# Running sums of a linear-attention block in plain fp32 instead of fp32r high and low halves

## The chip, the cores and the metric

The kernel runs on 1 core of one Trainium2 chip. The metric is device time of one execution in microseconds (us); several runs are given by their median. The engines are named as in the profile: PE is TensorE's matmul, PEld its weight load, DVE is VectorE, ACT is ScalarE, POOL is GpSimd, SP is SyncE.

## The reference

One transformer-like block over x of shape 4 x 512 x 128, all in fp32 (cut to what matters here):

```python
q, k, v = proj(Wq), proj(Wk), proj(Wv)            # 16 heads of 8
q, k = rope(q), rope(k)
qk = einsum('bhtd,bhsd->bhts', q, k) / sqrt(8) * decay   # decay: gamma_h ** (t - s), 0 for s > t
out = einsum('bhts,bhsd->bhtd', qk, v)
out = group_norm(out) * gn_weight + gn_bias       # over the 8 of a head
x = layernorm(x + out @ Wo.T)
h = bitlinear(x, w_fc) + gate * (x @ v.T @ fast_b.T @ u.T)
x = layernorm(x + bitlinear(relu(h) ** 2, w_proj))
```

## The kernel before

The 2048 tokens are cut into 16 tiles of 128 tokens, 4 tiles per sequence. The decay is folded into q and k (they are multiplied by powers of gamma), so that attention is a plain causal sum: for every token, head, value column e and key column d the kernel needs the sum of k[d] * v[e] over all earlier tokens. Group norm's mean is folded into V's weights, which leaves 7 value columns of a head instead of 8. One tile therefore has 16 x 7 x 8 = 896 products per token. GpSimd writes them (`outer`, line 324) into one of three buffers `kv`. TensorE sums them over the tokens of the tile with one triangular matrix of ones (`running_sums`, lines 850 to 858) into two PSUM banks: the first 9 heads, 504 columns, into `bank_cum[0]`, the other 7 heads, 392 columns, into `bank_cum[1]`. VectorE multiplies the sums with q (`times_q`, line 640) and adds over d (`sum_d`, line 649). What earlier tiles of the same sequence contribute goes through a small state matrix (`add_state`, line 870; `inter`, line 864).

From tile 3 on (`t_split = TPB - 1`), the first 504 columns are not multiplied as fp32. ScalarE copies them into `kv_hi`, a tensor of type fp32r (`split_high`, line 414); GpSimd subtracts this from `kv` and writes the rest into `kv_lo`, also fp32r (`split_low`, line 332); TensorE multiplies both, one after the other, into the same bank (lines 850 and 852), with an fp32r copy of the triangle, `tri_r`, that VectorE writes once at the start (line 758). The other 392 columns, and all columns of tiles 0 to 2, are multiplied as fp32 (line 858). In the profile an fp32 matmul leaves two records, one fp32r matmul leaves one.

The order is written out by hand, as a software pipeline. The program of each engine walks over 16 slots; in slot s an engine works on stages of several tiles. TensorE, in this order: the projection of tile s+2 (line 820), the transpose of q of tile s (839), the running sums of tile s (850 to 858), the transpose of the group-normed output `og_n` of tile s-2 (`o_transpose`, 879), the transpose of `x1` of tile s-3 (887), `inter` and `add_state` of tile s, the second feed-forward matmul of tile s-4 (`project_hidden`, 928), the output projection of tile s-2 (895, 897), the first feed-forward matmul of tile s-3 (`hidden`, 917). The first tile of a sequence has no `inter` and no q transpose, the last one no `add_state`; slots 14 and 15 have no projection left. GpSimd, in slot s: the rotary sum (309) of tile s+2, `split_low` of tile s+1, `outer` of tile s+2, the group-norm scaling of tile s-1 that writes `og_n` (339), the last scaling of tile s-4 (352). ScalarE, in slot s: the copy of transposed q (399), the square for group norm (418), the square of the relu (482) of tile s-4, `split_high` of tile s+1, the copies of the two transposes (446, 452), `inter_out` (407), the row squares (436), the roots (430), the relu (476), the first layer norm's scaling (468). Engines wait for each other by counting semaphores. After slot 15 a tail finishes tiles 12 to 15.

Of the kernel before, what the change touches and what calls it, by code (L numbers as in the profile page):

```python
# [35 lines left out]
P = 128  # L36
TPB = T // P
NT = B * TPB
# [5 lines left out]
KV = CV * DH  # L44
# [4 lines left out]
HALF = H_FIRST * DE * DH  # L49
# [28 lines left out]
def build(nc, x_t, w_qk, w_v_centre, w_o_norm, w_ffn, small, consts, out):  # L78
    f32 = mybir.dt.float32
    f32r = mybir.dt.float32r  # L80
    ALU = mybir.AluOpType
    ACT = mybir.ActivationFunctionType
# [3 lines left out]
    with ctx:  # L86
        def sb(name, shape, dtype=f32):
            return ctx.enter_context(nc.sbuf_tensor(name, shape, dtype))

        def bank(name):  # L90
            return ctx.enter_context(nc.psum_tensor(name, [P, 512], f32))

        def sem(name):
            return ctx.enter_context(nc.semaphore(name))
# [7 lines left out]
        tri, row_centre = masks_sb[:, 0:P], masks_sb[:, P:2 * P]  # L102
# [38 lines left out]
        vhat = sb("vhat", [P, 3, CV])  # L141
        kv = sb("kv", [P, 3, KV])

        kv_hi = sb("kv_hi", [P, 2, HALF], f32r)
        kv_lo = sb("kv_lo", [P, 2, HALF], f32r)
        tri_r = sb("tri_r", [P, P], f32r)

        prod = sb("prod", [P, 2, CV * (DH + 1)])
        qT = sb("qT", [C, 2, P])
        state = sb("state", [C, 2, CV])  # L150
# [22 lines left out]
        bank_cum = [bank("bank_cum0"), bank("bank_cum1")]  # L173
# [8 lines left out]
        ld_tri, ld_masks = sem("ld_tri"), sem("ld_masks")  # L182
# [15 lines left out]
        s_rot, s_vhat, s_qk, s_kv = sem("s_rot"), sem("s_vhat"), sem("s_qk"), sem("s_kv")  # L198
        s_cum, s_prod, s_o = sem("s_cum"), sem("s_prod"), sem("s_o")
        s_qT_ps, s_qT, s_inter_ps, s_inter = sem("s_qT_ps"), sem("s_qT"), sem("s_inter_ps"), sem("s_inter")  # L200
        s_state_ps, s_state = sem("s_state_ps"), sem("s_state")
        s_tri, s_kv_first = sem("s_tri"), sem("s_kv_first")
        s_hi, s_lo = sem("s_hi"), sem("s_lo")
        s_ogsq, s_hsq, s_ogn = sem("s_ogsq"), sem("s_hsq"), sem("s_ogn")
        s_oT_ps, s_oT, s_y_ps = sem("s_oT_ps"), sem("s_oT"), sem("s_y_ps")
        s_sd, s_rstd = sem("s_sd"), sem("s_rstd")
# [10 lines left out]
        def earlier(t):  # L217

            return (t // TPB) * (TPB - 1) + min(t % TPB + 1, TPB - 1)

        t_split = TPB - 1

        def splits(t):

            return max(t - t_split + 1, 0)

        def heads(ap):
            return ap.rearrange("p (h d) -> p h d", d=DH)
# [69 lines left out]
        @block.gpsimd  # L298
        def _(pool):
            nc.gpsimd.memset(eps_sb[:, :], EPS).then_inc(s_eps, 1)  # L300
            nc.gpsimd.memset(oT[:, :], 1.0).then_inc(s_ones, 1)

            def rotary_sum(t):
                pool.wait_ge(s_rot, t + 1)
                if t >= 3:
                    pool.wait_ge(s_prod, 2 * (t - 2))
                    pool.wait_ge(s_qT_ps, later(t - 3))
                    pool.wait_ge(s_state_ps, earlier(t - 3))
                nc.gpsimd.tensor_tensor(out=qk[:, t % 3, :], in0=rot_c[:, t % 2, :], in1=rot_s[:, t % 2, :],  # L309
                                        op=ALU.add).then_inc(s_qk, 1)  # L310

            def outer(t):

                h0 = H_FIRST if t == 0 else 0
                pool.wait_ge(s_qk, t + 1)
                pool.wait_ge(s_vhat, t + 1)
                if t >= 3:
                    pool.wait_ge(s_cum, 2 * (t - 2))
                if splits(t - 3):
                    pool.wait_ge(s_lo, splits(t - 3))  # L320
                i, shape = t % 3, [P, H - h0, DE, DH]
                k_b = heads(qk[:, i, C + h0 * DH:2 * C]).unsqueeze(2).to_broadcast(shape)
                v_b = v_heads(vhat[:, i, h0 * DE:CV]).unsqueeze(3).to_broadcast(shape)
                nc.gpsimd.tensor_tensor(out=kv[:, i, h0 * DE * DH:KV].rearrange("p (h e d) -> p h e d", h=H - h0, e=DE),  # L324
                                        in0=k_b, in1=v_b, op=ALU.mult).then_inc(s_kv, 1)

            def split_low(t):

                pool.wait_ge(s_hi, splits(t))
                if t >= t_split + 2:  # L330
                    pool.wait_ge(s_cum, 2 * (t - 2) + 1)
                nc.gpsimd.tensor_tensor(out=kv_lo[:, t % 2, :], in0=kv[:, t % 3, 0:HALF],  # L332
                                        in1=kv_hi[:, t % 2, :].bitcast(f32), op=ALU.subtract).then_inc(s_lo, 1)

            def group_norm_scale(t):
                pool.wait_ge(s_rstd, rstd_count(t, 1))
                if t >= 1:
                    pool.wait_ge(s_oT_ps, t)
                nc.gpsimd.tensor_tensor(out=v_heads(og_n[:, :]), in0=v_heads(o_sb[:, t % TPB, :]),  # L339
                                        in1=head_rstd(t).unsqueeze(2).to_broadcast([P, H, DE]),  # L340
                                        op=ALU.mult).then_inc(s_ogn, 1)

            def layer_norm_2_scale(t):
                if t < ta:
                    pool.wait_ge(s_rstd, rstd_count(t, 4))
                    rstd = rstds[:, t % 2, H + 1:H + 2]
                else:
                    pool.wait_ge(s_rrstd[1], t - ta + 1)
                    rstd = row_rstd[:, 1, t % 4:t % 4 + 1]
                if t >= 4:  # L350
                    pool.wait_ge(stored[t % 4], 16 * (t // 4))
                nc.gpsimd.tensor_tensor(out=x2[:, t % 4, :], in0=z[:, t % 4, :],  # L352
                                        in1=rstd.to_broadcast([P, C]),
                                        op=ALU.mult).then_inc(s_x2, 1)

            rotary_sum(0)
            outer(0)
            rotary_sum(1)
            outer(1)
            for s, t1, t2, t3, t4 in slots():  # L360
                if s + 2 < NT:
                    rotary_sum(s + 2)
                if t_split <= s + 1 < NT:
                    split_low(s + 1)
                if s + 2 < NT:
                    outer(s + 2)
                if t1 is not None:
                    group_norm_scale(t1)
                if s == 1:
                    pool.wait_ge(s_wproj, 2)  # L370
                    nc.gpsimd.tensor_tensor(out=proj_tern[:, :], in0=proj_above[:, :], in1=proj_below[:, :],
                                            op=ALU.subtract).then_inc(s_tern_proj, 1)
                    pool.wait_ge(s_wfc, 2)
                    nc.gpsimd.tensor_tensor(out=fc_tern[:, :, :], in0=fc_above[:, :, :], in1=fc_below[:, :, :],
                                            op=ALU.subtract).then_inc(s_tern_fc, 1)
                if t4 is not None:
                    layer_norm_2_scale(t4)
            for t in (ta, tb, tc):
                layer_norm_2_scale(t)
# [3 lines left out]
        def _(act):  # L383
# [17 lines left out]
            def inter_out(t):  # L401
# [3 lines left out]
                    act.wait_ge(s_o, t - 1)  # L405
                dst = prod[:, t % 2, :].rearrange("p (g d) -> p g d", d=DH + 1)[:, :, DH:DH + 1]
                act.activation(dst, bank_tr[:, 2 * P:2 * P + CV].unsqueeze(2), ACT.Copy).then_inc(s_inter, 1)  # L407

            def split_high(t):

                act.wait_ge(s_kv, t + 1)
                if t >= t_split + 2:
                    act.wait_ge(s_cum, 2 * (t - 2) + 1)
                act.activation(kv_hi[:, t % 2, :], kv[:, t % 3, 0:HALF], ACT.Copy).then_inc(s_hi, 1)  # L414

            def group_norm_square(t):
                act.wait_ge(s_o, t + 1)
# [120 lines left out]
            for s, t1, t2, t3, t4 in slots():  # L538
# [7 lines left out]
                if s == 1:  # L546
                    spread_scales(MH, MH + 1)
                    proj_marks(0)
                if t_split <= s + 1 < NT:
                    split_high(s + 1)  # L550
                if t2 is not None:
                    oT_out(t2)
                if t3 is not None:
# [50 lines left out]
        def _(dve):  # L604
# [149 lines left out]
            rotary(0)  # L754
            outer_first()
            rotary(1)
            dve.wait_ge(ld_tri, 16)
            nc.vector.tensor_copy(tri_r[:, :], tri).then_inc(s_tri, 1)
            dve.wait_ge(ld_masks, 16)
            for s, t1, t2, t3, t4 in slots():  # L760
                if s == 0:
# [47 lines left out]
        def _(pe):  # L809
# [31 lines left out]
            def running_sums(t, n):  # L841

                if t >= 1:
                    pe.wait_ge(s_prod, 2 * (t - 1) + n + 1)
                if n == 0 and t >= t_split:
                    pe.wait_ge(s_hi, splits(t))
                    pe.matmul(bank_cum[0][:, 0:HALF], tri_r[:, :], kv_hi[:, t % 2, :], start=True, stop=False)  # L850
                    pe.wait_ge(s_lo, splits(t))
                    pe.matmul(bank_cum[0][:, 0:HALF], tri_r[:, :], kv_lo[:, t % 2, :], start=False, stop=True).then_inc(s_cum, 1)
                else:
                    if n == 0 and t == 0:
                        pe.wait_ge(s_kv_first, 1)
                    else:
                        pe.wait_ge(s_kv, t + 1)
                    pe.matmul(bank_cum[n][:, 0:KV - HALF if n else HALF], tri,  # L858
                              kv[:, t % 3, n * HALF:KV if n else HALF], start=True, stop=True).then_inc(s_cum, 1)

            def inter(t):
                pe.wait_ge(s_qT, later(t))
# [200 lines left out]
```

## Time and profile before

| what | value |
|---|---|
| median of 3 runs | 100.23 us (99.02 to 101.01) |
| the profiled execution's own time | 98.53 us |
| its span, first to last instruction | 96.7 us |
| of it slots 3 to 15, TensorE | 23.3 to 82.9 us |
| the tail behind slot 15 | 82.9 to 96.7 us |

The span is what the profile's rows cover; 1.8 us of the execution's own time lie around it. A record of a matmul is drawn longer than the time by which it holds up the next one, since matmuls are pipelined: the end is modelled, and records overlap. What a matmul costs the engine is read from one start to the next start.

### The profile page before, as it was taken

What the parts mean: (1) busy time and instruction counts of PE and PEld (TensorE: products, weight loads), DVE (VectorE), ACT (ScalarE), POOL (GpSimd) and SP (SyncE); (2) the same over time, 40 slices, a digit from 0 to 9 for tenths busy, and PEclk for the clock granted to TensorE, in tenths of its full rate; (3) what the DMA queues carried; (4) which work ended last, traced back from release to release, by engine and by line L of the source; (5) the groups of instructions that cost most, each with busy time, mean ns of one, the idle gap of its engine ahead of it and who ended that gap; (6) DMA issues with size and microseconds to landing.
All of it is one profiled execution on the core that took longest, in us unless ns stands there. A gap on an engine that the chain in (4) does not pass through costs nothing. (4 is left out here: it accounts for less than half of the span.)

```text
span 96.7 us, 2171 instructions
## 1 busy us (share of the span) xinstructions
PE 88.2 (91%) x564; PEld 71.1 (74%) x564; DVE 70.9 (73%) x185; ACT 66.6 (69%) x246; POOL 68.6 (71%) x83
## 2 busy tenths in 40 slices
PE   5979999789899999999999999999999999789840
PEld 5745548368487887979797979797888878579840
DVE  0058949993968979798889797979788596756631
ACT  0420697955886878687959695969596976966860
POOL 1039965899999989898999899999989542100130
PEclk9999999999999999999999999999999999999999
DMA  1999900000000000100000100000000000000021
GB/s 47 280 259 389 359 19 0 0 0 7 3 3 0 0 27 0 37 0 27 0 27 0 31 8 26 12 19 21 7 27 7 27 3 27 0 27 0 0 61 54
DMA packets 4507, 4.45 MB, mean 46 GB/s; under 512 B 512, under 2 KB 3456, under 8 KB 4496
## 3 DMA queue, kind: packets, MB, share of 16 engines
q1 hardware_dynamic: 3744, 3.70, 12.0%
q10 hardware_dynamic: 752, 0.62, 2.0%
q8 instruction: 5, 0.08, 0.4%
q14 instruction: 6, 0.05, 0.2%
HBM read 3.27 MB, written 1.05 MB: 45 GB/s over the span
## 5 line engine op out<-in xcount | busy, mean ns | idle before, releaser
L324 POOL TENSOR_TENSOR kv<-qk,vhat 128x896 f32<-128x896 f32 (+1 forms) x16 | 27.3, 1708 | 0.5 <-DVE vhat L626 0.3
L640 DVE TENSOR_TENSOR prod<-bank_cum,qk 128x504 f32<-128x504 f32 (+1 forms) x32 | 19.7, 615 | 0.4 <-PE bank_cum L858 0.4
L649 DVE TENSOR_REDUCE o_sb<-prod 128x112 f32<-128x1008 f32 (+1 forms) x16 | 18.7, 1166 | 0.8 <-ACT prod L407 0.7
L332 POOL TENSOR_TENSOR kv_lo<-kv,kv_hi 128x504 fp32r<-128x504 f32 x13 | 16.4, 1264 | 2.9 <-ACT kv_hi L414 2.8
L309 POOL TENSOR_TENSOR qk<-rot_c,rot_s 128x256 f32<-128x256 f32 x16 | 11.8, 735 | 7.6 <-DVE rot_s L615 7.1
L858 PE MATMUL bank_cum<-kv,masks_sb 128*128 128x392 f32 (+1 forms) x38 | 15.9, 509 | 0.0
L917 PE MATMUL bank_h<-x1T,w1T 128*128 128x128 f32 x108 | 14.4, 276 | 0.0
L917 PEld LDWEIGHTS bank_h<-x1T,w1T 128*128 128x128 f32 x108 | 13.2, 192 | 0.0
L928 PE MATMUL bank_qkv<-w2T,r 128*128 128x128 f32 x96 | 13.0, 279 | 0.2 <-ACT r L482 0.2
L928 PEld LDWEIGHTS bank_qkv<-w2T,r 128*128 128x128 f32 x96 | 11.7, 192 | 0.5 <-ACT r L482 0.4
L820 PE MATMUL bank_qkv<-wqkvT,xT 128*128 128x368 f32 x30 | 11.9, 478 | 0.0
L436 ACT ACTIVATE squares<-bank_y 128x128 f32<-128x128 f32 x14 | 3.9, 277 | 11.4 <-PE bank_y L897 11.4
L613 DVE TENSOR_TENSOR rot_c<-bank_qkv,tables_sb 128x256 f32<-128x256 f32 x16 | 6.7, 418 | 5.0 <-DMA tables_sb<-in_consts 4.2
L482 ACT ACTIVATE r<-relu 128x512 f32<-128x512 f32 (+1 forms) x16 | 9.4, 589 | 0.1
L858 PEld LDWEIGHTS bank_cum<-kv,masks_sb 128*128 128x128 f32 x38 | 6.9, 189 | 2.5 <-issue 1.1
L339 POOL TENSOR_TENSOR og_n<-o_sb,rstds 128x112 f32<-128x112 f32 x15 | 6.0, 399 | 3.2 <-DVE rstds L677 3.2
L476 ACT ACTIVATE relu<-bank_h 128x512 f32<-128x512 f32 (+1 forms) x14 | 7.9, 565 | 0.4 <-PE bank_h L917 0.2
L414 ACT ACTIVATE kv_hi<-kv 128x504 fp32r<-128x504 f32 x13 | 8.1, 623 | 0.0
L700 DVE TENSOR_TENSOR z<-bank_qkv,x 128x128 f32<-128x128 f32 x12 | 3.5, 291 | 6.2 <-PE bank_qkv L928 6.2
L352 POOL TENSOR_TENSOR x<-z,row_rstd 128x128 f32<-128x128 f32 x3 | 1.2, 398 | 8.8 <-DVE row_rstd L682 8.8
L677 DVE RECIPROCAL rstds<-sds 128x18 f32<-128x18 f32 (+3 forms) x17 | 4.4, 257 | 3.5 <-ACT sds L430 2.8
L895 PE MATMUL bank_y<-masks_sb,xT 128*128 128x128 f32 x32 | 6.3, 279 | 0.7 <-DVE x L718 0.7
(120 smaller groups left out, 199.1 us busy)
## 6 DMA issues: line engine op xcount, KB each, us to landing
tables_sb<-in_consts SPq DMA_DIRECT2D x4, 264.0 KB, 5.6
out_x<-x SPq DMA_DIRECT2D x16, 64.0 KB, 1.5
xT<-in_x_t SPq DMA_DIRECT2D x3, 256.0 KB, 7.8
ffn_in<-in_w_ffn SPq DMA_DIRECT2D x1, 512.0 KB, 7.5
xT<-in_x_t SPq DMA_DIRECT2D x2, 128.0 KB, 4.5
wqkvT<-in_w_qk ACTq DMA_DIRECT2D x1, 128.0 KB, 3.3
masks_sb<-in_consts ACTq DMA_DIRECT2D x1, 128.0 KB, 5.0
w_vc_sb<-in_w_v_centre ACTq DMA_DIRECT2D x1, 120.0 KB, 4.1
```

Of the source, the lines that this page charges most:

```text
L309: nc.gpsimd.tensor_tensor(out=qk[:, t % 3, :], in0=rot_c[:, t % 2, :], in1=rot_s[:, t % 2, :], op=ALU.add).then_inc(s_qk, 1)
L324: nc.gpsimd.tensor_tensor(out=kv[:, i, h0 * DE * DH:KV].rearrange("p (h e d) -> p h e d", h=H - h0, e=DE), in0=k_b, in1=v_b, op=ALU.mult). ...
L332: nc.gpsimd.tensor_tensor(out=kv_lo[:, t % 2, :], in0=kv[:, t % 3, 0:HALF], in1=kv_hi[:, t % 2, :].bitcast(f32), op=ALU.subtract).then_inc ...
L414: act.activation(kv_hi[:, t % 2, :], kv[:, t % 3, 0:HALF], ACT.Copy).then_inc(s_hi, 1)
L476: act.activation(relu[:, 0:n], hidden_bank(t)[:, 0:n], ACT.Relu).then_inc(s_relu, 1)
L482: act.activation(r2[:, t % 2, 0:n], relu[:, 0:n], ACT.Square).then_inc(s_r2, 1)
L640: nc.vector.tensor_tensor(out=dst, in0=sums, in1=q_b, op=ALU.mult).then_inc(s_prod, 1)
L649: nc.vector.tensor_reduce(out=o_sb[:, j, :], in_=groups(t)[:, :, 0:DH + (j >= 1)], axis=AX.X, op=ALU.add).then_inc(s_o, 1)
L820: pe.matmul(bank_qkv[:, 0:2 * C + CV], xT[:, t, :], wqkvT[:, :], start=True, stop=True).then_inc(s_qkv_ps, 1)
L858: pe.matmul(bank_cum[n][:, 0:KV - HALF if n else HALF], tri, kv[:, t % 3, n * HALF:KV if n else HALF], start=True, stop=True).then_inc(s_c ...
L917: last = pe.matmul(hidden_place(t, m), w1T[:, m * P:(m + 1) * P], x1T[:, t % 2, :], start=True, stop=True)
L928: last = pe.matmul(ffn_place(t), r2[:, t % 2, m * P:(m + 1) * P], w2T[:, m, :], start=(m == 0), stop=(m == MH - 1))
```

## The change

The halves go. The running sums of all tiles are multiplied as fp32, straight from `kv`, with the fp32 triangle. ScalarE's 13 copies (line 414), GpSimd's 13 subtractions (line 332) and VectorE's one cast (line 758) are taken out, with their semaphores and the waits on them. On TensorE 13 pairs of fp32r matmuls become 13 fp32 matmuls of the same 504 columns. Nothing else is touched. The core of the diff:

```diff
-        kv_hi = sb("kv_hi", [P, 2, HALF], f32r)
-        kv_lo = sb("kv_lo", [P, 2, HALF], f32r)
-        tri_r = sb("tri_r", [P, P], f32r)
...
             def outer(t):
...
                 if t >= 3:
                     pool.wait_ge(s_cum, 2 * (t - 2))
-                if splits(t - 3):
-                    pool.wait_ge(s_lo, splits(t - 3))
...
-            def split_low(t):
-
-                pool.wait_ge(s_hi, splits(t))
-                if t >= t_split + 2:
-                    pool.wait_ge(s_cum, 2 * (t - 2) + 1)
-                nc.gpsimd.tensor_tensor(out=kv_lo[:, t % 2, :], in0=kv[:, t % 3, 0:HALF],
-                                        in1=kv_hi[:, t % 2, :].bitcast(f32), op=ALU.subtract).then_inc(s_lo, 1)
...
                 if s + 2 < NT:
                     rotary_sum(s + 2)
-                if t_split <= s + 1 < NT:
-                    split_low(s + 1)
                 if s + 2 < NT:
                     outer(s + 2)
...
-            def split_high(t):
-
-                act.wait_ge(s_kv, t + 1)
-                if t >= t_split + 2:
-                    act.wait_ge(s_cum, 2 * (t - 2) + 1)
-                act.activation(kv_hi[:, t % 2, :], kv[:, t % 3, 0:HALF], ACT.Copy).then_inc(s_hi, 1)
...
-                if t_split <= s + 1 < NT:
-                    split_high(s + 1)
...
-            dve.wait_ge(ld_tri, 16)
-            nc.vector.tensor_copy(tri_r[:, :], tri).then_inc(s_tri, 1)
             dve.wait_ge(ld_masks, 16)
...
                 if t >= 1:
                     pe.wait_ge(s_prod, 2 * (t - 1) + n + 1)
-                if n == 0 and t >= t_split:
-                    pe.wait_ge(s_hi, splits(t))
-                    pe.matmul(bank_cum[0][:, 0:HALF], tri_r[:, :], kv_hi[:, t % 2, :], start=True, stop=False)
-                    pe.wait_ge(s_lo, splits(t))
-                    pe.matmul(bank_cum[0][:, 0:HALF], tri_r[:, :], kv_lo[:, t % 2, :], start=False, stop=True).then_inc(s_cum, 1)
+                if n == 0 and t == 0:
+                    pe.wait_ge(s_kv_first, 1)
                 else:
-                    if n == 0 and t == 0:
-                        pe.wait_ge(s_kv_first, 1)
-                    else:
-                        pe.wait_ge(s_kv, t + 1)
-                    pe.matmul(bank_cum[n][:, 0:KV - HALF if n else HALF], tri,
-                              kv[:, t % 3, n * HALF:KV if n else HALF], start=True, stop=True).then_inc(s_cum, 1)
+                    pe.wait_ge(s_kv, t + 1)
+                pe.matmul(bank_cum[n][:, 0:KV - HALF if n else HALF], tri,
+                          kv[:, t % 3, n * HALF:KV if n else HALF], start=True, stop=True).then_inc(s_cum, 1)
```

How the programs stand now. TensorE in slot 5, from the projection of tile 7 to the state of tile 5, before (`bank_cum` are the banks of the running sums, `masks_sb` holds the triangle, the row centring and the identity):

```order
L820 MATMUL bank_qkv<-wqkvT,xT 128x368
L839 MATMUL bank_tr<-masks_sb,qk 128x128
L850 MATMUL bank_cum<-kv_hi,tri_r 128x504
L852 MATMUL bank_cum<-kv_lo,tri_r 128x504
L858 MATMUL bank_cum<-kv,masks_sb 128x392
L879 MATMUL bank_io<-masks_sb,og_n 112x128
L887 MATMUL bank_io<-masks_sb,x 128x128
L864 MATMUL bank_tr<-state,qT 128x112
```

The same place of TensorE after the change:

```order
L786 MATMUL bank_qkv<-wqkvT,xT 128x368
L805 MATMUL bank_tr<-masks_sb,qk 128x128
L818 MATMUL bank_cum<-kv,masks_sb 128x504
L818 MATMUL bank_cum<-kv,masks_sb 128x392
L839 MATMUL bank_io<-masks_sb,og_n 112x128
L847 MATMUL bank_io<-masks_sb,x 128x128
L824 MATMUL bank_tr<-state,qT 128x112
```

Two rows of 504 columns became one; the order of all others is as before. (The lines have other numbers, since the file is shorter.)

GpSimd at the end of slot 1 and in slot 2, from the weights' ternary marks to the rotary sum of slot 3, before:

```order
L374 TENSOR_TENSOR fc_tern<-fc_above,fc_below 128x512
L309 TENSOR_TENSOR qk<-rot_c,rot_s 128x256
L332 TENSOR_TENSOR kv_lo<-kv,kv_hi 128x504
L324 TENSOR_TENSOR kv<-qk,vhat 128x896
L339 TENSOR_TENSOR og_n<-o_sb,rstds 128x112
L309 TENSOR_TENSOR qk<-rot_c,rot_s 128x256
```

The same place of GpSimd after the change:

```order
L351 TENSOR_TENSOR fc_tern<-fc_above,fc_below 128x512
L298 TENSOR_TENSOR qk<-rot_c,rot_s 128x256
L311 TENSOR_TENSOR kv<-qk,vhat 128x896
L318 TENSOR_TENSOR og_n<-o_sb,rstds 128x112
L298 TENSOR_TENSOR qk<-rot_c,rot_s 128x256
```

The subtraction that stood ahead of the outer product and of `og_n` is gone, here and in 12 more slots; `og_n` of tile 1 now follows the outer product of tile 4 with one instruction less ahead of it.

## Rows read from the trace of the kernel before

**Rows 1.** The page: busy us, share of the span, instructions; TensorE's granted clock in 40 slices
```profile
PE 88.2 (91%) x564; PEld 71.1 (74%) x564; DVE 70.9 (73%) x185; ACT 66.6 (69%) x246; POOL 68.6 (71%) x83
...
PEclk9999999999999999999999999999999999999999
```
**Rows 2.** Timeline of PE in slot 9: start us, us drawn, engine, line, operation
```profile
50.87 0.78 PE L820 MATMUL bank_qkv<-wqkvT,xT 128*128 128x368 f32 x2
51.49 0.27 PE L839 MATMUL bank_tr<-masks_sb,qk 128*128 128x128 f32 x1
51.52 0.48 PE L850 MATMUL bank_cum<-kv_hi,tri_r 128*128 128x504 f32 x1
51.84 0.39 PE L852 MATMUL bank_cum<-kv_lo,tri_r 128*128 128x504 f32 x1
52.06 0.82 PE L858 MATMUL bank_cum<-kv,masks_sb 128*128 128x392 f32 x2
52.72 0.27 PE L879 MATMUL bank_io<-masks_sb,og_n 128*112 128x128 f32 x1
...
54.73 1.06 PE L917 MATMUL bank_h<-x1T,w1T 128*128 128x128 f32 x8
55.62 0.78 PE L820 MATMUL bank_qkv<-wqkvT,xT 128*128 128x368 f32 x2
```
**Rows 3.** Busy us by engine from 33 to 46 us: PE, PEld, DVE, ACT, POOL; clock
```profile
33.00:46.00 13.00, 13.00 (x92) 11.11 (x91) 11.08 (x29) 10.21 (x39) 11.95 (x16) 1.00 0.06 17
```
**Rows 4.** Timeline of PE in slot 1: both running sums of tile 1, then the next matmul
```profile
13.37 1.67 PE L858 MATMUL bank_cum<-kv,masks_sb 128*128 128x504 f32 x4
14.87 1.28 PE L833 MATMUL bank_io<-pe_warm 128*128 128x128 f32 x10
```
**Rows 5.** Timeline of PE in slot 3; in brackets idle time before, and its releaser
```profile
24.46 0.82 PE L858 MATMUL bank_cum<-kv,masks_sb 128*128 128x392 f32 x2
25.76 0.32 PE L879 MATMUL bank_io<-masks_sb,og_n 128*112 128x128 f32 x1 [0.47 <-POOL og_n L339]
...
26.95 1.16 PE L917 MATMUL bank_h<-x1T,w1T 128*128 128x128 f32 x8
27.94 0.78 PE L820 MATMUL bank_qkv<-wqkvT,xT 128*128 128x368 f32 x2
```
**Rows 6.** Timeline of POOL in slot 2
```profile
22.43 1.24 POOL L332 TENSOR_TENSOR kv_lo<-kv,kv_hi 128x504 fp32r<-128x504 f32 x1
23.64 1.72 POOL L324 TENSOR_TENSOR kv<-qk,vhat 128x896 f32<-128x896 f32 x1
25.34 0.37 POOL L339 TENSOR_TENSOR og_n<-o_sb,rstds 128x112 f32<-128x112 f32 x1
```
**Rows 7.** Timeline of DVE: the cast, its successor, and what releases og_n of tile 1
```profile
8.47 0.22 DVE L758 CAST tri_r<-masks_sb 128x128 fp32r<-128x128 f32 x1
9.04 0.68 DVE L640 TENSOR_TENSOR prod<-bank_cum,qk 128x504 f32<-128x504 f32 x1 [0.36 <-PE bank_cum L858]
...
24.26 0.27 DVE L677 RECIPROCAL rstds<-sds 128x17 f32<-128x17 f32 x1 [1.68 <-ACT sds L430]
```
**Rows 8.** Timeline of PE: first matmuls of slots 14 and 15, a wait, first matmul behind slot 15
```profile
74.05 0.27 PE L839 MATMUL bank_tr<-masks_sb,qk 128*128 128x128 f32 x1
...
78.48 0.27 PE L839 MATMUL bank_tr<-masks_sb,qk 128*128 128x128 f32 x1
...
80.59 1.16 PE L928 MATMUL bank_qkv<-w2T,r 128*128 128x128 f32 x8 [0.18 <-ACT r L482]
...
82.92 0.27 PE L879 MATMUL bank_io<-masks_sb,og_n 128*112 128x128 f32 x1
```
**Rows 9.** Groups by line, engine and shape: count, busy us, mean ns, idle before and releaser
```profile
L332 POOL TENSOR_TENSOR kv_lo<-kv,kv_hi 128x504 fp32r<-128x504 f32 x13 | 16.4, 1264 | 2.9 <-ACT kv_hi L414 2.8
```
**Rows 10.** Waits: engine, line, waited for; us in total, times, longest
```profile
PEld bank_io L879 <- POOL og_n L339: 4.2, 7, 1.2
PE bank_io L879 <- POOL og_n L339: 1.0, 2, 0.5
```

More of the change, by code:

```diff
@@ L201, in build @@
         s_state_ps, s_state = sem("s_state_ps"), sem("s_state")
-        s_tri, s_kv_first = sem("s_tri"), sem("s_kv_first")
-        s_hi, s_lo = sem("s_hi"), sem("s_lo")
+        s_kv_first = sem("s_kv_first")
         s_ogsq, s_hsq, s_ogn = sem("s_ogsq"), sem("s_hsq"), sem("s_ogn")
@@ L219, in earlier @@
             return (t // TPB) * (TPB - 1) + min(t % TPB + 1, TPB - 1)
-        t_split = TPB - 1
-        def splits(t):
-            return max(t - t_split + 1, 0)
         def heads(ap):
```

## The prediction

> **What bounds the kernel now.** I read the page first. TensorE is busy for 91% of the span, and its clock stands at the full level, the higher of its two, in every slice [rows 1]. A busy TensorE proves little, since its records are drawn longer than they hold the engine; so the second view is its timeline, read from start to start. In slot 9 [rows 2] the projection of 368 columns holds the engine from 50.87 to 51.49, 0.62 us; the second fp32r matmul of 504 columns from 51.84 to 52.06, 0.22; the fp32 sums of 392 columns from 52.06 to 52.72, 0.66; four fp32 matmuls of 128 columns from 54.73 to 55.62, 0.89. That is 1.68, 1.68 and 1.74 ns per column for fp32 whatever the shape, and 0.44 for one fp32r matmul. Steps that follow the columns so evenly are streams and not waits. The slot lasts 4.75 us, and I find no place in it for a wait: from 33 to 46 us PE is busy for 13.00 of 13.00 us, while GpSimd has 11.95, VectorE 11.08 and ScalarE 10.21 [rows 3]. So TensorE bounds slots 4 to 13 by its streams alone.
>
> It does not bound the ends. In slot 3 it stands still until GpSimd's `og_n` comes [rows 5], in slots 14 and 15 it is late in the same way, at last for ScalarE's square `r` [rows 8]. Behind slot 15 a chain of small steps through all engines runs to the end.
>
> **What the change adds.** Thirteen tiles, 3 to 15, trade two fp32r matmuls of 504 columns for one fp32 matmul of 504. The price of the new one stands in the trace, since tiles 0 to 2 use it: in slot 1 both running sums take from 13.37 to 14.87, 1.50 us [rows 4], less 0.66 for the 392 columns leaves 0.84 (1.67 ns per column, as above). The pair that goes costs twice 0.22, 0.44. Its upper end: transpose and pair together take from 51.49 to 52.06, 0.57 [rows 2], so the pair would cost 0.57 if the transpose cost nothing. A quarter of the 504 columns at the same rate is 0.11 for the transpose, which leaves 0.46. I take 0.45. So a tile costs 0.84 - 0.45 = 0.39 us more on TensorE, with 0.27 and 0.40 as the ends, and 13 tiles 5.1 us (3.5 to 5.2).
>
> The page "FP8 and Floating Point Precision" of the Trainium skill (TensorE Precision Notes) says that true fp32 takes four passes through the array, and names beside it a reduced kind that reads fp32 and cuts it short. If a pass is what one fp32r matmul takes, the fp32 matmul would be 4 x 0.22 = 0.88 and the 13 tiles 5.6 us, an estimate from that page. The rows give 3.8 passes, and I stay with them.
>
> **What it removes.** GpSimd loses 13 subtractions of 1264 ns, 16.4 us of busy time [rows 9], ScalarE as many copies of 504 columns, VectorE one cast of 0.22 us. In slots 4 to 13 this gives nothing, since these engines already have time left beside TensorE. The cast gives nothing either: the instruction behind it waits 0.36 us more for TensorE's first sums [rows 7], which come when they come. In three places something comes back.
>
> Slot 3. From the 392 columns' start at 24.46 to the next projection at 27.94 TensorE needs 3.48 us [rows 5]. Slot 9 needs 3.56 for that stretch [rows 2], but with `project_hidden` in it (eight passes, as `hidden`: 0.89) and a state update (112 columns against 392 that take 0.66: about 0.2), which slot 3 has not. Without waits slot 3 would take 3.56 - 0.89 - 0.2 = 2.47; so 1.01 us of it are waits. 0.64 of them is `og_n`: TensorE was free at 24.46 + 0.66 = 25.12, the transpose starts at 25.76. GpSimd reached `og_n` at 25.34 behind a subtraction of 1.24 us [rows 6]. Without that it would be there at 24.10, and then wait for VectorE's `rstds`, which ends at 24.53 [rows 7]; with 0.37 for itself `og_n` is ready at 24.9. TensorE comes at 25.12 + 0.39 = 25.51. The wait is gone, and `rstds` is late next, but not late enough. The other 0.37 us are `oT` and `x1T`, ScalarE's copies behind the two transposes; they come earlier by what the transposes do, and ScalarE has one copy less ahead of them. I take the whole 1.0 us as given back (at least 0.64).
>
> Slots 14 and 15. They have no projection, so without waits slot 14 would take 4.75 - 0.62 = 4.13 us and slot 15, which has no state update either, 3.93. They take 4.43 and 4.44 [rows 8]: 0.30 and 0.51 us are waits. TensorE now comes 0.39 later to each of these waits in its slot. That covers slot 14's 0.30 in full and 0.39 of slot 15's; I take 0.69 (0 if ScalarE and GpSimd slip by as much as TensorE; 0.81 if all goes).
>
> The tail hangs on slot 15's end and keeps its length; its chain holds no running sum. Nor does the change add a wait: the new matmul waits for `kv` where the old one waited for the two halves made from `kv`, which came later. Buffers are freed no later than before in the order of the program: `outer` still waits for the sums of three tiles earlier.
>
> **The sum.** 5.1 - 1.0 - 0.7 = 3.4 us more. The profiled execution's own time is 98.53 us (span 96.7 and 1.8 around it), so it would become 101.9. It lies 1.7 us below the median of the runs shown, 100.23; the change is in the span, so I add the same 3.4 to the median: 103.6 us.
>
> **The rivals.** First, TensorE has room, and the longer stream fills it: not slower. PE's ends are modelled, and the weight loads are busy for only 11.11 of 13.00 us in the middle [rows 3]. The waits list adds that weight loads waited 4.2 us for `og_n` in 7 places and matmuls 1.0 in 2 [rows 10]; were TensorE held up by GpSimd in most slots, then 1.26 us less on GpSimd per slot would pay for 0.39 more on TensorE. The place would be the transpose of `og_n` in every slot, and it decides from the point where `og_n` ends later than the 392 columns' stream. Then the 5.1 are hidden and the 1.7 still come back: 96.8 us for the profiled execution, 98.5 on the median. The page "Perfetto Trace Analysis" of the Trainium skill (Identifying the Most-Contended Engine) would have headroom on TensorE judged by the busy share of its weight loads, not of its matmuls; by that rule there is a seventh of TensorE's time to spare here. Against it: the transpose starts 0.66 us behind the 392 columns, the length of their stream [rows 2]; loads stand ready ahead of streams, and a load that waits while a stream runs costs nothing. Loads of 128 columns beneath streams of 368 to 504 must show gaps.
>
> Second, nothing comes back. The waits in slots 3, 14 and 15 stay because the other engines slip with TensorE: 98.53 + 5.1 = 103.6, on the median 105.3. For it: three engines are near 80% or more in the middle [rows 3], and each wait removed shows another behind it. Against: in slot 3 the next one late, `rstds`, is 0.6 us too early to matter.
>
> Third, VectorE takes over. The first sums reach it 0.39 later in a slot, and if its multiplication, and with it all that follows, has no slack, a slot grows by up to another 0.39, in ten slots 3.9: 105.8, on the median 107.5. Against: VectorE works for 11.08 of 13.00 us [rows 3], some 4.05 of a slot of 4.75, and the slot itself grows.
>
> **How the numbers follow.** Forecast 0.72, TensorE has room 0.11, nothing comes back 0.13, VectorE takes over 0.04. A measurement of this kernel tells about 2% from no change, here 2.0 us. The forecast's own ends are 3.5 - 1.8 = 1.7 and 5.2 us, so a little of it, 0.05, falls within 2%; of the first rival 0.08 is within 2% and 0.03 beyond it on the fast side. That makes faster 0.03, same 0.08 + 0.05 = 0.13, slower 0.67 + 0.13 + 0.04 = 0.84. The range goes from 100.23 + 1.3, just under the forecast's lower end, to the second rival's 105.3 and a tenth: 101.5 to 105.4. It leaves out the first and the third rival, 0.15.
>
> **What would show it.** In the profile after: 13 more pairs of records of 504 fp32 columns, with 0.84 us to the next start; the slot of 4.75 us becomes 5.14, with TensorE still without a gap; the wait of TensorE for `og_n` in slot 3 gone, and slot 3's stretch from the 392 columns to the next projection near 2.5 us; slots 14 and 15 near 4.5 and 4.4 us; the tail 13.8 us long as before; GpSimd busy about 52 us instead of 68.6. The forecast is wrong if the slots in the middle grow by anything but 0.35 to 0.42 us, or if TensorE shows new waits on VectorE.

## The result, and the profile after

The change made the kernel slower: 103.17 us, median of 4 runs (102.12 to 104.14), against 100.25 us (99.02 to 101.01), 2.92 us more. Either kernel has runs that take some 2 us longer than its others, so ratios here and below compare the fast runs alone: 1.0374, with a 95% interval of 1.0307 to 1.0441. The forecast was 3.4 us more, 103.6 on the median, a ratio of 1.034. The profiled execution of the changed kernel took 104.14 us (span 102.2).

One thing has to be known before the two profiles are compared. In the profile of after, TensorE's matmuls between 7 and 10 us take up to about twice as long as in that of before. The rows below show it, and `before_filled` tests whether the scatter of the times comes from it. So the two traces are compared from the start of slot 3 on.

Timeline of PE in the kernel before, the projection of tile 1 and the step behind it, then the first matmuls of slots 3 and 5:

```profile
6.44 0.80 PE L820 MATMUL bank_qkv<-wqkvT,xT 128*128 128x368 f32 x2
7.08 0.83 PE L833 MATMUL bank_h<-pe_warm 128*128 128x128 f32 x6
...
23.27 0.78 PE L820 MATMUL bank_qkv<-wqkvT,xT 128*128 128x368 f32 x2
...
32.44 0.79 PE L820 MATMUL bank_qkv<-wqkvT,xT 128*128 128x368 f32 x2
```

The same places in the kernel after (L786 is the projection, L818 the running sums, L839 the transpose of `og_n`, L855 and L857 the output projection, L877 `hidden`), and behind them the rest of slot 3:

```profile
7.02 1.46 PE L786 MATMUL bank_qkv<-wqkvT,xT 128*128 128x368 f32 x2
8.27 1.49 PE L799 MATMUL bank_h<-pe_warm 128*128 128x128 f32 x6
...
25.33 0.79 PE L786 MATMUL bank_qkv<-wqkvT,xT 128*128 128x368 f32 x2
...
26.06 1.67 PE L818 MATMUL bank_cum<-kv,masks_sb 128*128 128x504 f32 x4
27.56 0.27 PE L839 MATMUL bank_io<-masks_sb,og_n 128*112 128x128 f32 x1
...
28.00 0.40 PE L855 MATMUL bank_y<-masks_sb,xT 128*128 128x128 f32 x2
28.36 0.49 PE L857 MATMUL bank_y<-woT,oT 113*128 113x128 f32 x2
28.68 1.06 PE L877 MATMUL bank_h<-x1T,w1T 128*128 128x128 f32 x8
29.58 0.78 PE L786 MATMUL bank_qkv<-wqkvT,xT 128*128 128x368 f32 x2
...
34.38 0.78 PE L786 MATMUL bank_qkv<-wqkvT,xT 128*128 128x368 f32 x2
```

The projection of 368 columns holds the engine for 0.64 us in one execution and 1.25 in the other, from a part of the program that the change doesn't touch; when slot 3 begins, the trace of after is 2.06 us behind, and 1.49 of them arise between this projection and the next one of 368 columns (7.02 to 10.84 against 6.44 to 8.77). In slot 3 itself the wait for `og_n` [rows 5] is gone: the transpose starts 1.50 us behind the sums, and 1.50 is what the streams of 504 and 392 columns take [rows 4].

Slot 9 of the kernel after, and the first matmuls of slots 14, 15 and of the tail:

```profile
54.36 0.78 PE L786 MATMUL bank_qkv<-wqkvT,xT 128*128 128x368 f32 x2
54.98 0.27 PE L805 MATMUL bank_tr<-masks_sb,qk 128*128 128x128 f32 x1
55.09 1.67 PE L818 MATMUL bank_cum<-kv,masks_sb 128*128 128x504 f32 x4
56.59 0.27 PE L839 MATMUL bank_io<-masks_sb,og_n 128*112 128x128 f32 x1
...
59.49 0.79 PE L786 MATMUL bank_qkv<-wqkvT,xT 128*128 128x368 f32 x2
...
79.47 0.27 PE L805 MATMUL bank_tr<-masks_sb,qk 128*128 128x128 f32 x1
...
83.98 0.27 PE L805 MATMUL bank_tr<-masks_sb,qk 128*128 128x128 f32 x1
...
88.42 0.27 PE L839 MATMUL bank_io<-masks_sb,og_n 128*112 128x128 f32 x1
```

Slot 9 grew from 4.75 us [rows 2] to 5.13; the transpose takes 0.11, the sums 1.50, so 504 fp32 columns cost 0.84. Slots 14 and 15 take 4.51 and 4.44, hardly more than before [rows 8]. Put together, from start to start:

| stretch of TensorE's program | before, us | after, us | difference |
|---|---|---|---|
| slot 3 | 4.67 | 4.25 | -0.42 |
| slot 4 | 4.50 | 4.80 | +0.30 |
| slots 5 to 13 | 41.61 | 45.09 | +3.48 |
| slot 14 | 4.43 | 4.51 | +0.08 |
| slot 15 | 4.44 | 4.44 | 0.00 |
| tail to the end of the span | 13.78 | 13.78 | 0.00 |
| sum | 73.43 | 76.87 | +3.44 |

Slots 5 to 13 grew by 0.387 us each on average, and their 3.48 us are nearly the whole price; slot 3's gain goes against slot 4's loss. The nine are not equally long: before, slots 5, 6, 9, 10 and 13 take 4.74 or 4.75 us, slots 7 and 11, which have no state update, 4.53, and slots 8 and 12, which have no transpose of q and no `inter`, 4.41. Each of them grew by 0.38 or 0.39. Busy us by engine from 33 to 46 us, after (PE, PEld, DVE, ACT, POOL; clock), and what GpSimd waits for (us in all, how often, the longest):

```profile
33.00:46.00 13.00, 13.00 (x85) 10.30 (x85) 10.50 (x26) 8.44 (x35) 7.69 (x11) 1.00 0.04 11
```

```profile
POOL og_n L318 <- DVE rstds L645: 22.8, 15, 3.8
```

And the same wait in the kernel before:

```profile
POOL og_n L339 <- DVE rstds L677: 3.2, 3, 1.4
```

TensorE is as full as before [rows 3], all others have more time left. GpSimd, which came late before, now waits for `rstds` in 15 tiles, 22.8 us in all, where it waited 3 times and 3.2 us.

### The profile page after: what moved, and what is told of

Its sections match the earlier page's. It is cut to its first block and busy times, and to the rows that moved or that the text cites. A ratio compares the mean times of both kernels' runs of the same rounds, so it can differ in the third digit from the quotient of the medians.

```text
span 102.2 us, 2112 instructions
## 1 busy us (share of the span) xinstructions
PE 94.4 (92%) x564; PEld 72.8 (71%) x564; DVE 71.4 (70%) x184; ACT 61.4 (60%) x233; POOL 53.3 (52%) x70
## 2 busy tenths in 40 slices
DMA packets 4506, 4.44 MB, mean 43 GB/s; under 512 B 512, under 2 KB 3456, under 8 KB 4496
## 5 line engine op out<-in xcount | busy, mean ns | idle before, releaser
L818 PE MATMUL bank_cum<-kv,masks_sb 128*128 128x504 f32 (+1 forms) x64 | 27.3, 547 | 0.0
L818 PEld LDWEIGHTS bank_cum<-kv,masks_sb 128*128 128x128 f32 x64 | 11.4, 195 | 9.5 <-issue 8.5
L318 POOL TENSOR_TENSOR og_n<-o_sb,rstds 128x112 f32<-128x112 f32 x15 | 6.0, 397 | 22.8 <-DVE rstds L645 22.8
L877 PE MATMUL bank_h<-x1T,w1T 128*128 128x128 f32 x108 | 14.3, 275 | 0.0
L877 PEld LDWEIGHTS bank_h<-x1T,w1T 128*128 128x128 f32 x108 | 13.2, 192 | 0.0
L786 PE MATMUL bank_qkv<-wqkvT,xT 128*128 128x368 f32 x30 | 12.5, 501 | 0.0
L416 ACT ACTIVATE oT<-bank_io 112x128 f32<-112x128 f32 x16 | 4.4, 275 | 7.1 <-PE bank_io L839 6.9
L855 PE MATMUL bank_y<-masks_sb,xT 128*128 128x128 f32 x32 | 6.3, 279 | 0.7 <-DVE x L686 0.7
L583 DVE TENSOR_TENSOR rot_s<-bank_qkv,tables_sb 128x256 f32<-128x256 f32 x16 | 6.6, 414 | 0.0
L400 ACT ACTIVATE sds<-sums,eps_sb 128x18 f32<-128x18 f32 (+3 forms) x17 | 5.3, 309 | 2.1 <-ACT squares L406 1.9
```

The source lines that it names most:

```text
L583: nc.vector.tensor_tensor(out=rot_s[:, i, :].rearrange("p (g a b) -> p g a b", a=2, b=DH // 2), in0=swapped, in1=by_token[:, j, 2 * C:4 * ...
L786: pe.matmul(bank_qkv[:, 0:2 * C + CV], xT[:, t, :], wqkvT[:, :], start=True, stop=True).then_inc(s_qkv_ps, 1)
L818: pe.matmul(bank_cum[n][:, 0:KV - HALF if n else HALF], tri, kv[:, t % 3, n * HALF:KV if n else HALF], start=True, stop=True).then_inc(s_c ...
L877: last = pe.matmul(hidden_place(t, m), w1T[:, m * P:(m + 1) * P], x1T[:, t % 2, :], start=True, stop=True)
```

## Experiments

All are compared with the kernel before, run on the same chip in turn; the number that opens each result is the ratio to it, with its 95% interval. Times by slots are from start to start on PE, and totals from the start of slot 3.

**again: the changed kernel once more.**

> The changed kernel once more, for a tighter interval and a second profile. Theory A (TensorE's streams are the bound; 0.385 us more in each of 13 slots, 1.6 to 1.7 of it given back in slots 3, 4, 14, 15): ratio to the kernel before 1.034, slot 9 of 5.13 us against 4.75. Theory B (nothing is given back, the engines slip together): 1.051.

1.0372 (1.034 to 1.0404), slot 9 of 5.13 us (54.39 to 59.52). Theory A's slots hold, and its ratio stands at the lower edge of the interval; B, that nothing is given back, lies outside the interval.

**pe_only: TensorE's part of the change alone.** The halves are still written, nobody reads them.

```diff
-                if n == 0 and t >= t_split:
-                    pe.wait_ge(s_hi, splits(t))
-                    pe.matmul(bank_cum[0][:, 0:HALF], tri_r[:, :], kv_hi[:, t % 2, :], start=True, stop=False)
-                    pe.wait_ge(s_lo, splits(t))
-                    pe.matmul(bank_cum[0][:, 0:HALF], tri_r[:, :], kv_lo[:, t % 2, :], start=False, stop=True).then_inc(s_cum, 1)
...
+                pe.matmul(bank_cum[n][:, 0:KV - HALF if n else HALF], tri,
+                          kv[:, t % 3, n * HALF:KV if n else HALF], start=True, stop=True).then_inc(s_cum, 1)
```

> TensorE multiplies plain fp32 in all tiles, but ScalarE and GpSimd still write both halves, which nobody reads. Theory A: middle slots 5.13 us as in the changed kernel; in slot 3 og_n still stands behind the subtraction and comes about 0.2 us late, so 0.4 us less is given back than in the changed kernel: 3.8 us more than before, ratio 1.039. Theory C (the copies and subtractions cost or hold TensorE something in every slot, so that their removal paid part of the change's price): middle slots longer than 5.2 us, ratio 1.045 or more.

1.0453 (1.0367 to 1.054). PE in slot 3, then two middle slots:

```profile
24.76 0.79 PE L820 MATMUL bank_qkv<-wqkvT,xT 128*128 128x368 f32 x2
...
25.49 1.67 PE L852 MATMUL bank_cum<-kv,masks_sb 128*128 128x504 f32 x4
27.25 0.32 PE L873 MATMUL bank_io<-masks_sb,og_n 128*112 128x128 f32 x1
29.44 0.78 PE L820 MATMUL bank_qkv<-wqkvT,xT 128*128 128x368 f32 x2
...
39.37 0.78 PE L820 MATMUL bank_qkv<-wqkvT,xT 128*128 128x368 f32 x2
...
44.51 0.78 PE L820 MATMUL bank_qkv<-wqkvT,xT 128*128 128x368 f32 x2
```

A middle slot takes 5.14 us, with 13 copies and 13 subtractions still in the program: in the middle they cost nothing, which answers theory C. The ratio alone would not, as it stands at C's 1.045, and its interval holds A's 1.039 too. Slot 3 takes 4.68 instead of 4.25; `og_n` comes 0.26 late (27.25 against 25.49 + 1.50). In all 77.34 us from slot 3 on, 3.9 more than before; expected were 3.8. The intervals of this run and of `again` overlap, so that the 0.43 between them rests on the trace alone.

**release_only: the other part alone.** TensorE keeps its pairs.

```diff
-                if t_split <= s + 1 < NT:
-                    split_low(s + 1)
...
-                if t_split <= s + 1 < NT:
-                    split_high(s + 1)
...
+            for dst in (kv_hi, kv_lo):
+                act.activation(dst[:, :, :].rearrange("p i n -> p (i n)"), tables_sb[:, 0:2 * HALF], ACT.Copy).then_inc(s_hi, 1)
```

> The pair of fp32r matmuls stays, on halves that ScalarE writes once at the start from a table; the 13 copies and 13 subtractions are left out, so the first 504 columns' sums are not those of the reference. Theory A: middle slots stay at 4.75 us; slot 3 loses its waits (0.8 to 1.0 us) and slot 4 0.1; slots 14 and 15 keep most of theirs, since those wait for ScalarE's square: 1.0 us less than before, ratio 0.990. Theory C (GpSimd or ScalarE hold TensorE in most slots): middle slots 4.4 us or less, ratio under 0.96.

0.9972 (0.9953 to 0.999): a gain, but by the ratio about a third of what was expected (0.990), and 0.42 us in the trace. The middle slots stay (4.74, from 43.16 back to 38.42), which again is against C. Slot 3:

```profile
25.09 0.79 PE L803 MATMUL bank_qkv<-wqkvT,xT 128*128 128x368 f32 x2
...
26.28 0.82 PE L841 MATMUL bank_cum<-kv,masks_sb 128*128 128x392 f32 x2
26.94 0.27 PE L862 MATMUL bank_io<-masks_sb,og_n 128*112 128x128 f32 x1
27.05 0.27 PE L870 MATMUL bank_io<-masks_sb,x 128*128 128x128 f32 x1
27.46 0.47 PE L847 MATMUL bank_tr<-state,qT 128*128 128x112 f32 x2
...
29.26 0.78 PE L803 MATMUL bank_qkv<-wqkvT,xT 128*128 128x368 f32 x2
```

`og_n` is in time (0.66 behind the 392 columns), but then the `inter` matmul starts 0.41 us behind the transpose ahead of it, where a transpose needs 0.11. It waits for ScalarE's copy `qT`, which stands behind the copy of the weights `w1T`:

```profile
26.65 0.59 ACT L562 ACTIVATE w1T<-bank_h 128x512 f32<-128x512 f32 x1
27.12 0.28 ACT L387 ACTIVATE qT<-bank_tr 128x128 f32<-128x128 f32 x1
```

`qT` ends at 27.40, and the matmul begins at 27.46. The wait has moved from GpSimd to ScalarE, and slot 3 falls to 4.17 only, not to 3.9 or less. Slots 14 and 15 stay at 4.44, and 0.2 is lost in the tail, where VectorE's `og_n` comes later behind ScalarE's roots; why there was not tried.

**half_tiles: the halves from tile 9 on.**

```diff
-        t_split = TPB - 1
+        t_split = 9
```

> The halves begin at tile 9 instead of tile 3, so tiles 3 to 8 are plain fp32. Theory A, which is linear in tiles: 6 x 0.385 = 2.3 us, less the 0.8 and 0.1 given back in slots 3 and 4, so 1.4 us more than before, ratio 1.014; slots 5 to 8 grow to 5.13 us, slots 9 to 13 stay at 4.75. Theory D (the price is paid at the ends and not per tile): ratio near 1.034 or near 1.00.

1.0196 (1.01 to 1.0292), with A's 1.014 inside; the trace gives 74.86 us from slot 3 on, 1.43 more than before. PE, slots 5, 6 and 9, 10:

```profile
33.89 0.78 PE L820 MATMUL bank_qkv<-wqkvT,xT 128*128 128x368 f32 x2
...
39.02 0.78 PE L820 MATMUL bank_qkv<-wqkvT,xT 128*128 128x368 f32 x2
...
53.87 0.79 PE L820 MATMUL bank_qkv<-wqkvT,xT 128*128 128x368 f32 x2
...
58.62 0.78 PE L820 MATMUL bank_qkv<-wqkvT,xT 128*128 128x368 f32 x2
```

5.13 us where the tile is plain fp32, 4.75 where it is in halves, in one execution. The price is paid per tile; D is out, since neither 1.034 nor 1.00 lies in the interval.

**high_only: a shorter stream than before.**

```diff
-                    pe.matmul(bank_cum[0][:, 0:HALF], tri_r[:, :], kv_hi[:, t % 2, :], start=True, stop=False)
-                    pe.wait_ge(s_lo, splits(t))
-                    pe.matmul(bank_cum[0][:, 0:HALF], tri_r[:, :], kv_lo[:, t % 2, :], start=False, stop=True).then_inc(s_cum, 1)
+                    pe.matmul(bank_cum[0][:, 0:HALF], tri_r[:, :], kv_hi[:, t % 2, :], start=True, stop=True).then_inc(s_cum, 1)
```

> The kernel before without the low halves: TensorE multiplies only the fp32r high half of tiles 3 to 15, GpSimd subtracts nothing. It leaves out what the low half holds, so its sums are rounded. Theory A (TensorE's stream sets the middle slots, downward too): each middle slot 0.22 us shorter, 4.53 against 4.75; slot 3 0.5 shorter as in release_only plus up to 0.2; slots 14 and 15 as before, since ScalarE's square holds them: 2.8 us less in all, ratio 0.972. Theory E (VectorE or another engine takes over as soon as TensorE's stream gets shorter): middle slots shorter by less than 0.15 us, ratio above 0.985.

0.9772 (0.9731 to 0.9813), and from slot 3 on the trace is 2.08 us shorter than before, not 2.8. PE at the starts of slots 7 to 10, with the second feed-forward matmul of slot 8, and the square `r` that this matmul needs:

```profile
40.85 0.78 PE L810 MATMUL bank_qkv<-wqkvT,xT 128*128 128x368 f32 x2
...
45.28 0.78 PE L810 MATMUL bank_qkv<-wqkvT,xT 128*128 128x368 f32 x2
...
47.22 1.16 PE L916 MATMUL bank_qkv<-w2T,r 128*128 128x128 f32 x8
...
49.56 0.78 PE L810 MATMUL bank_qkv<-wqkvT,xT 128*128 128x368 f32 x2
...
54.08 0.78 PE L810 MATMUL bank_qkv<-wqkvT,xT 128*128 128x368 f32 x2
```

```profile
46.55 0.62 ACT L472 ACTIVATE r<-relu 128x512 f32<-128x512 f32 x1
```

Slot 9 takes 4.52 us, as A has it, and so do the other four long slots (4.51 or 4.52). But slots 7 and 8 take 4.43 and 4.28, only 0.10 and 0.13 less than before, and slots 11 and 12 are like them: there theory E holds. In slot 8 the matmul starts right behind the end of `r` (47.17), so here `r` is what TensorE waited for; the next run shows by which way. Slots 5 to 13 together give 1.60 us back and not nine times 0.22, and slot 3 with 4.45 only 0.22, where 0.5 to 0.7 was expected: it still shows waits for `og_n`, `qT` and `oT`.

**rounded_all: the shortest stream.** GpSimd writes fp32r, TensorE multiplies all 896 columns once.

```diff
-        kv = sb("kv", [P, 3, KV])
+        kv = sb("kv", [P, 3, KV], f32r)
...
+                if t >= t_split:
+                    pe.wait_ge(s_tri, 1)
+                    pe.matmul(place, tri_r[:, :], columns, start=True, stop=True).then_inc(s_cum, 1)
```

> GpSimd writes the products as fp32r and TensorE multiplies all 896 columns of tiles 3 to 15 once, as fp32r; no copies, no subtractions. It leaves out the low part of every product. By the streams alone a middle slot would lose 0.22 + 0.49 = 0.71 us, 4.04 against 4.75, and the ratio would be about 0.93. Theory E2: below about 4.3 us another engine (VectorE works for 4.05 us of a slot, ScalarE for 3.2) sets the slot, TensorE shows waits in the middle slots, ratio 0.945 to 0.965.

0.9679 (0.9634 to 0.9725). PE in slot 9, and ScalarE's square `r` in slot 10 with the matmul that needs it:

```profile
49.17 0.78 PE L797 MATMUL bank_qkv<-wqkvT,xT 128*128 128x368 f32 x2
...
52.50 0.39 PE L873 MATMUL bank_y<-woT,oT 113*128 113x128 f32 x2
...
53.61 0.78 PE L797 MATMUL bank_qkv<-wqkvT,xT 128*128 128x368 f32 x2
...
55.72 1.16 PE L904 MATMUL bank_qkv<-w2T,r 128*128 128x128 f32 x8
...
56.94 0.39 PE L873 MATMUL bank_y<-woT,oT 113*128 113x128 f32 x2
```

```profile
52.92 0.28 ACT L415 ACTIVATE squares<-bank_y 128x128 f32<-128x128 f32 x1 [1.09 <-PE bank_y L873]
...
55.03 0.63 ACT L461 ACTIVATE r<-relu 128x512 f32<-128x512 f32 x1
```

The slot takes 4.44 us and not 4.04. The ring that sets it can be followed in these rows: the output projection (52.50) releases ScalarE's row square (52.92), ScalarE then works without a gap above 0.17 us to the end of `r` (55.66), that releases `project_hidden` (55.72), and the next output projection follows at 56.94, 4.44 us after the last. Slots 14 and 15 of the kernel before run at the same 4.43 and 4.44 [rows 8]. So this is theory E2's second bound, 0.31 us beneath the slot of before [rows 2], a little less far than E2's 4.3 us; the ratio, too, lies just above its range. The ring is made of TensorE and ScalarE. Slots 8 and 12, in which ScalarE has no `qT` to copy (0.16 us from its start to the next), take 4.28, and slots 7 and 11 take 4.44; these are the lengths that high_only had there, so that run had reached the same bound in four slots.

**split4: halves from tile 4 on,** `t_split = TPB`.

> The halves begin at tile 4 instead of tile 3, so tile 3 alone is plain fp32 and its subtraction no longer stands ahead of og_n. Theory A with the slots as measured in half_tiles: slot 3 takes 4.25 us instead of 4.67 although TensorE streams 0.385 more in it, slot 4 then 4.41 instead of 4.50; 0.5 us less than before, ratio 0.995. If a tile costs 0.385 us wherever it stands, the ratio is 1.004.

1.0005 (0.9972 to 1.0039): no gain over before, and both expectations missed, A's 0.995 clearly and the 1.004 of a price that is the same everywhere by a hair. Slot 3 takes 4.45 and slot 4 4.72 us (23.24, 27.69, 32.41), 9.17 together, as before (4.67 + 4.50), and neither A's 4.25 nor its 4.41 came. The weight loads of the output projection in slot 3 and of the `og_n` transpose in slot 4:

```profile
26.47 0.30 PEld L897 LDWEIGHTS bank_y<-woT,oT 113*128 113x128 f32 x2 [0.34 <-ACT oT L446]
...
29.68 0.13 PEld L879 LDWEIGHTS bank_io<-masks_sb,og_n 128*112 128x112 f32 x1 [0.72 <-POOL og_n L339]
```

Tile 4's copy now stands in slot 3 ahead of ScalarE's `oT`, and its subtraction ahead of the next `og_n`, which makes the transpose 0.25 late (29.68 against 28.77 + 0.66); the wait moved one slot on. In half_tiles, where the halves begin at tile 9, no such wait shows.

**before_filled and after_filled: dummy matmuls at the start,** in both kernels.

```diff
-            warm(6)
+            warm(8)
             project_first()
...
                 pe.matmul(bank_y[:, 0:CV], w_v, centred, start=True, stop=True).then_inc(s_wv_ps, 1)
+                warm(2)
                 pe.wait_ge(s_wv, 1)
```

> The kernel before with 8 instead of 6 dummy matmuls ahead of the first projection and 2 more between the V weights' matmul and the one that waits for them. Theory F (the 2 us by which executions of one kernel differ come from TensorE running its first matmuls, up to about 10 us, at half speed in some executions; a gap in its work ahead of 4.4 us lets that happen): all runs near 98.5 us, spread under 0.7 us, ratio to all runs of before about 0.985. Theory G (the scatter is something else): runs spread over 2 us as before, ratio 1.00 or slightly above.

> The changed kernel with the same dummy matmuls. Theory A and F: all runs near 102.0 us, 3.4 us above before_filled. Theory G: spread over 2 us as the changed kernel's runs.

12 runs of before_filled lie between 98.53 and 99.36 us, while 18 runs of before beside them lie between 98.55 and 100.94; 6 runs of after_filled lie between 102.0 and 102.81. So F holds as far as the spread goes, though 0.83 us is more than its 0.7, but the best time is not better (1.0011, 0.9991 to 1.0031), and 0.985 against all runs of before did not come: the medians are 98.83 and 98.80. Nor did the dummies keep the slow step out: in the traces of before_filled and after_filled the very first projection, of 256 columns, is drawn with 1.06 us, in that of split4_filled with 0.60, while the projection of 368 columns behind it takes 0.64 in all three. That the gap is the cause is not shown. The medians, 98.83 and 102.47, give the change's price without the wide scatter: 3.6 us, a ratio of 1.037. The two traces give 3.40 from slot 3 on (76.91 less 73.51), and 0.40 more ahead of it, which was not followed up.

**split4_filled: split4 with them.**

> split4 with the dummy matmuls of before_filled. Theory A and F: runs between 98.0 and 98.8 us, median 98.3, 0.5 us below before_filled.

12 runs, 98.43 to 99.32, median 99.03, where 98.3 was expected: again no gain, 1.0009 (0.9977 to 1.0042) of the kernel before.

## Why the prediction was right, and the step in it that failed

TensorE bounds the middle: shown. One tile costs the same 0.38 to 0.39 us whether the halves are still made (pe_only) or not (again), and the price follows the number of tiles (half_tiles). It works downward too, but only as far as the ring of 4.44 us lets it: 0.23 less for 0.22 us of stream in the five long slots, 0.09 to 0.14 in the four shorter ones (high_only). The forecast took 4.75 us for the slot; five of the nine are that long, and the others are shorter by just the streams that they lack, 0.22 for a state update, 0.33 for the transpose and `inter`.

The price of a tile: forecast 0.39, measured 0.387 in slots 5 to 13. Thirteen times that is 5.03 us, against 5.1. The page "FP8 and Floating Point Precision" of the Trainium skill (TensorE Precision Notes) counts four passes for true fp32. With one fp32r matmul taken as a pass, the trace is near it, 0.84 to 0.22 or 3.8, and four times 0.22 would have set the price too high by half a microsecond.

What comes back: forecast 1.0 in slot 3 and 0.7 in slots 14 and 15. Measured, by 0.387 less the differences of the table (the price of slots 5 to 13 taken for these too): 0.81 in slot 3, 0.09 in slot 4, 0.31 and 0.39 in slots 14 and 15; 1.6 in all. Slots 14 and 15 came as worked out: TensorE comes later to the waits that the ring of 4.44 us had set there. In slot 3 the step that failed is the one on the copies `oT` and `x1T`: "they come earlier by what the transposes do, and ScalarE has one copy less ahead of them. I take the whole 1.0 us as given back". The output projection's second matmul, which needs `oT`, still starts 0.36 behind the first, and `hidden` 0.32 behind that, where 0.22 each is the stream: 0.24 us stay, nearly the 0.27 of before (0.37 and 0.34). ScalarE's copy in the kernel after:

```profile
28.03 0.28 ACT L416 ACTIVATE oT<-bank_io 112x128 f32<-112x128 f32 x1 [0.21 <-PE bank_io L839]
```

ScalarE stood idle for 0.21 us until the transpose of `og_n` released it, so its queue is not what held the copy. The copy came earlier, and the matmul that needs it came earlier with it. From the transpose (27.56) through the copy (28.03 to 28.31) back to that matmul (28.36) it takes 0.80 us, and TensorE has 0.66 us of other matmuls in between (27.56 to 28.00 and another 0.22), since `add_state` and `project_hidden`, which fill it elsewhere, are missing in slot 3. That makes 0.14 of the 0.24 us; why the other 0.10 falls at `hidden` was not followed up. The sign "near 2.5 us" from the 392 columns to the next projection came out at 2.68 (26.06 + 0.84 to 29.58). Where TensorE comes earlier still, in release_only, another copy is late, `qT`, and there ScalarE's queue does hold it.

The sum: 3.4 forecast, 3.44 in the trace from slot 3 on, 3.6 between the filled kernels' medians. That it met to a few hundredths is luck in the small terms: slot 3 gave 0.19 less, slot 4 0.09 more, and the streams cost 0.04 to 0.07 less.

The rivals. That TensorE has room: false. The page "Perfetto Trace Analysis" of the Trainium skill (Identifying the Most-Contended Engine) judges TensorE's headroom by the arithmetic done against the peak and by the weight loads' busy share. Here the loads' share fell from 11.11 [rows 3] to 10.30 of 13.00 us while every middle slot grew, so the trace disagrees that such a share leaves time to use: a load of 128 columns beneath a longer stream is simply a smaller part of it. That nothing comes back: false, by 1.6 us. That VectorE takes over: false; the first sums reach it later, but the list of TensorE's waits after shows for VectorE only those that it showed before, at the start and in the tail.

## What to carry to other kernels

Read TensorE from start to start and divide by the columns; where the same figure comes out for every shape, the slot is made of streams, and work taken from other engines in it was worth nothing here. Price a swap of number formats by that figure, and look at the ends of the pipeline, where another engine is late: there a longer stream is partly free, but a wait that is a way through another engine and back stays, since freeing that engine of other work does not shorten it. Before a pipeline's stream is made shorter, look for the slot that is already short of work: its length (4.44 us here) was the next bound, and the shorter middle slots reached it first.

## What the runs showed of the hardware

An fp32 matmul cost 1.67 ns per column on TensorE, in two records, an fp32r one 0.44 ns in one record, so that two fp32r matmuls took about half of one fp32 matmul's time. And part of TensorE's first 10 us ran at either of two speeds: the projection of 368 columns took 0.64 us in one execution and 1.25 in another, about a factor of two, as between the clock's two levels of 1.2 and 2.4 GHz, while the page's clock row reads full throughout in both, that of after as that of before [rows 1]. With more dummy matmuls ahead, the 30 runs of the three filled kernels stayed within 0.9 us of each other, each kernel by itself; whether the gap ahead of the first projection is what lets it happen was not shown.
